# Combine weights spread by DMA instead of by select matmuls, in a macaron FFN–attention–FFN block

## The chip, the cores and the metric

One core of a Trainium2 chip runs the whole program. The time is device time in microseconds (us), the median of several executions. A core has TensorE (PE, with its weight loads listed apart as PEld), VectorE (DVE), ScalarE (ACT), GpSimd (POOL) and SyncE (SP, which here only issues DMAs). Each works through its own list of instructions in order, and semaphores join the lists.

## The reference, cut to what matters

The input x is (16, 256, 128) in fp32, so 4096 tokens of width 128. The block is

    x = x + 0.5 * FFN(layernorm(x))
    x = x + attention(layernorm(x))      # linear attention, 16 heads of 8, 64 random features
    x = x + 0.5 * FFN(layernorm(x))      # the same FFN weights again

The FFN is a mixture of 16 experts of inner width 64, plus one shared expert of inner width 128:

    scores  = sigmoid(x @ gate_kernel) + gate_bias
    (4 groups of 4 experts; the 2 groups with the best top-2 sums stay; of those the top 4 experts)
    combine[n, e] = 2.5 * score / (sum of the 4 kept scores), 0 for the other experts
    inter_e = silu(x @ w_gate[e]) * (x @ w_up[e])
    y       = sum over e of combine[:, e] * (inter_e @ w_down[e])
    y      += (silu(x @ sw_gate) * (x @ sw_up)) @ sw_down

All 16 experts are computed for all tokens. The weight combine[n, e] multiplies inter_e ahead of the down product.

## The kernel before

The tokens go in chunks of 512 (4 tiles of 128), so 8 chunks in each FFN. The FFN works transposed: hidden units on the partitions, 512 tokens along the row. Two experts of width 64 fill 128 partitions, so a chunk has 8 expert pairs and the shared expert, 9 blocks (`BLOCKS`, index j; j = 8 is the shared one). Every product is made in three passes over fp32r operands split into a high and a low part (`three_passes`, L1133): hi·hi, hi·lo, lo·hi.

For block j of a chunk, TensorE (L1176 to L1268) issues in this order: the gate product G (3 matmuls into `pG`), the up product U (3 into `pU`), one select matmul that spreads the combine weights of the pair over 128 partitions into `pC` (L1229), and the down product of block j−3 (3 into `pY`, which sums over all blocks). Ten matmuls of 512 columns for an expert block, nine for the shared one. Small transposes stand between them: of the next-but-one chunk's normalised x (L1142), of the last chunk's y (L1173), the router's logits (L1149) and scores (L1155), and the transposed combine weights of this chunk (L1159), which come after G of block 0.

ScalarE takes silu of G (L579), copies the product to its rounded high part `gated_hi` (L498), and, once in each chunk, loads the sigmoid table, makes the scores of the chunk after next (L524) and loads the silu table again. It copies the transposed combine weights to SBUF in four pieces (`combine_copy`, L526). VectorE multiplies `pC` by silu(G) (L893, into `weighted`), then `pU` by `weighted` (L906, into `gated`), and does the router of the next chunk in 14 small steps placed after the products of blocks 1 to 7. The last two (L869, L871) split the combine weights into a high and a low part. GpSimd makes `gated_lo` (L426). PSUM is full: two banks each for `pG` and `pU`, one each for `pC`, `pY`, `T0`, `T1`; the shared block's G goes to `T0`.

The attention goes in 16 rows of 256 tokens. In each row TensorE transposes 16 stacks of q/k parts (L1303, 128 x 104, fp32 with the identity as moving operand) in two groups of 8.

SyncE issues the loads: x chunk by chunk, each after the one before has landed (L349), four copies of the select matrix (L345), and after the x chunks the attention's weights and 13 small pieces of the random features (L358, L359). In the second FFN it stores each chunk when it is done (L363).

## Time and profile before

| | |
|---|---|
| time, median of 3 runs | 600.47 us (599.51 to 601.11) |
| the profiled execution | 599.05 us, its span 597.2 us |
| mean granted TensorE clock | 0.98 of full |
| PE / PEld / DVE / ACT / POOL busy | 89% / 67% / 69% / 68% / 42% |
| first FFN, attention, second FFN | to about 220 us, to about 405 us, to the end |

Busy shares are averages over all three stages. A 512-column matmul shows as 0.39 us busy although the next one starts 0.23 us after it: matmuls overlap in the pipeline, so TensorE's speed is read from the starts and not from the durations.

### The profile page before, as it was taken

Reading aid. Unit: us, or ns where it says so; the run is one execution under the profiler, and the core shown is the slowest. Engines: PE = TensorE matmul, PEld = TensorE weight load, DVE = VectorE, ACT = ScalarE, POOL = GpSimd, SP = SyncE. Lnnn points to the kernel's source line nnn. Section 1 sums busy time; section 2 is a strip of 40 time slices with the busy share of each in tenths; the row PEclk is TensorE's granted clock in tenths of the full one; section 3 lists DMA queues with packets and bytes.
Section 4 is the critical chain, followed back from the end, with each engine's and each line's share of the span. In section 5 each row is a group of like instructions: output and inputs, shape, how many; then the busy total and the mean of one; then the engine's idle time right before and its main releaser. Section 6 shows DMA issues by size and latency. Waiting matters only on the chain.

```text
span 597.2 us, 11839 instructions
## 1 busy us (share of the span) xinstructions
PE 533.4 (89%) x3280; PEld 402.6 (67%) x3280; DVE 415.0 (69%) x1251; ACT 405.3 (68%) x820; POOL 253.4 (42%) x287
## 2 busy tenths in 40 slices
PE   1399999999999787999999999967999999999996
PEld 0267777777777565666676766645777777777884
DVE  2797887887876643556656566557887887886853
ACT  3568668677756355878788787755768677777563
POOL 2356565466465331212222121212565566474554
PEclk9999999999999897999999999986999999999999
DMA  6400000000000000000000000000000000000001
GB/s 192 118 10 1 1 0 1 0 0 0 1 0 2 1 1 0 2 2 1 0 0 0 0 0 2 1 2 1 2 1 19 18 0 18 18 0 18 19 0 35
DMA packets 5934, 7.22 MB, mean 12 GB/s; under 512 B 904, under 2 KB 5392, under 8 KB 5904
## 3 DMA queue, kind: packets, MB, share of 16 engines
q1 hardware_dynamic: 5472, 5.10, 3.0%
q10 hardware_dynamic: 432, 1.77, 0.8%
q8 instruction: 13, 0.21, 0.1%
q14 instruction: 17, 0.14, 0.1%
HBM read 4.77 MB, written 2.10 MB: 11 GB/s over the span
## 4 chain that ended last, share of the span: by engine, by line
PE 46%; ACT 8%; DVE 6%; issue 4%; POOL 1%; ACTq 0%; POOLq 0%; DVEq 0%
PE T L1303 5%; PE T L1296 4%; PE pU L1351 3%; PE pU L1372 3%; PE pU L1134 2%; PE pG L1134 2%; PE pU L1135 2%; PE pC L1229 2%; PE pU L1136 2%; PE pG L1136 2%; PE pG L1135 2%; PE pY L1134 2%; PE pG L1337 2%; PE pY L1136 2%; PE pY L1135 2%
## 5 line engine op out<-in xcount | busy, mean ns | idle before, releaser
L426 POOL TENSOR_TENSOR gated_lo<-gated,gated_hi 128x512 fp32r<-128x512 f32 x144 | 185.5, 1292 | 144.2 <-ACT gated_hi L498 144.2
L579 ACT ACTIVATE silu_g<-pG 128x512 f32<-128x512 f32 x128 | 76.3, 596 | 83.3 <-PE pG L1136 80.3
L893 DVE TENSOR_TENSOR weighted<-pC,silu_g 128x512 f32<-128x512 f32 x128 | 88.2, 689 | 63.3 <-ACT silu_g L579 35.8
L498 ACT ACTIVATE gated_hi<-gated 128x512 fp32r<-128x512 f32 x144 | 90.0, 625 | 13.5 <-DVE gated L906 12.8
L906 DVE TENSOR_TENSOR gated<-pU,weighted 128x512 f32<-128x512 f32 x128 | 88.5, 691 | 6.8 <-DVE weighted L893 3.1
L1134 PE MATMUL pU<-x_hi,w_hi 128*128 (+1 forms) x144 | 58.7, 408 | 3.1 <-DVE gated L906 3.1
L1134 PE MATMUL pY<-gated_hi,w_hi 128*128 128x512 f32 x144 | 57.0, 396 | 2.9 <-POOL gated_lo L426 2.9
L1135 PE MATMUL pU<-x_lo,w_hi 128*128 (+1 forms) x144 | 57.1, 397 | 0.0
L1136 PE MATMUL pU<-x_hi,w_lo 128*128 (+1 forms) x144 | 56.9, 395 | 0.0
L1136 PE MATMUL pY<-gated_hi,w_lo 128*128 128x512 f32 x144 | 56.6, 393 | 0.0
L1135 PE MATMUL pY<-gated_lo,w_hi 128*128 128x512 f32 x144 | 56.4, 392 | 0.0
L1134 PE MATMUL pG<-x_hi,w_hi 128*128 (+1 forms) x128 | 56.3, 440 | 0.0
L1229 PE MATMUL pC<-combine_t,sel_r 128*128 128x512 f32 x128 | 51.2, 400 | 2.8 <-ACT combine_t L498 2.4
L465 POOL TENSOR_TENSOR X<-X,bout_rows 128x256 f32 (+1 forms) x16 | 11.7, 728 | 94.3 <-DVE X L1044 94.3
L1135 PE MATMUL pG<-x_lo,w_hi 128*128 (+1 forms) x128 | 50.9, 398 | 0.0
L1136 PE MATMUL pG<-x_hi,w_lo 128*128 (+1 forms) x128 | 50.8, 397 | 0.0
L648 ACT ACTIVATE silu_g<-pG 128x512 f32<-128x512 f32 x64 | 38.3, 599 | 11.1 <-PE pG L1337 11.1
L1303 PE MATMUL T<-ident,stack 128*104 128x128 f32 x256 | 34.6, 278 | 10.5 <-DVE stack L1017 9.6
L641 ACT ACTIVATE exp_k<-pG 128x512 f32<-128x512 f32 x64 | 36.1, 593 | 3.1 <-PE pG L1328 3.1
L1303 PEld LDWEIGHTS T<-ident,stack 128*104 128x104 f32 x256 | 28.2, 132 | 13.9 <-issue 12.7
L1134 PEld LDWEIGHTS pU<-x_hi,w_hi 128*128 128x128 f32 x144 | 27.4, 190 | 11.1 <-DVE gated L906 5.4
L1134 PEld LDWEIGHTS pY<-gated_hi,w_hi 128*128 128x128 f32 x144 | 27.2, 189 | 10.8 <-POOL gated_lo L426 3.7
(151 smaller groups left out, 1084.2 us busy)
## 6 DMA issues: line engine op xcount, KB each, us to landing
X<-x_dram SPq DMA_DIRECT2D x8, 256.0 KB, 2.7
out_dram<-X SPq DMA_DIRECT2D x8, 256.0 KB, 2.1
exp_k<-wall_dram ACTq DMA_DIRECT2D x1, 576.0 KB, 5.1
silu_g<-wall_dram ACTq DMA_DIRECT2D x1, 576.0 KB, 6.7
gated<-wall_dram ACTq DMA_DIRECT2D x1, 576.0 KB, 9.7
sel_raw<-pair_sel_dram SPq DMA_DIRECT2D x4, 128.0 KB, 8.0
wqkv_sb<-wqkv_dram SPq DMA_DIRECT2D x1, 192.0 KB, 2.8
rf_raw<-rft_dram SPq DMA_DIRECT2D x12, 2.0 KB
```

Of the source, the lines that this page charges most:

```text
L426: nc.gpsimd.tensor_tensor(gated_lo[:, j % 3], gated[:, j % 3], gated_hi[:, j % 3].bitcast(F32), ALU.subtract).then_inc(gated_lo_done, 1)
L498: return nc.scalar.activation(o, i, ACT.Copy)
L579: nc.scalar.activation(silu_g[:, j % 4], pG[:, j % 2], ACT.Silu).then_inc(silu_done, 1)
L641: nc.scalar.activation(exp_k[:, cols], pG[:, u % 2], ACT.Exp, scale=NF ** -0.5).then_inc(exp_done, 1)
L648: nc.scalar.activation(exp_q[:, u * CT:(u + 1) * CT], pG[:, u % 2], ACT.Exp, scale=NF ** -0.5).then_inc(exp_done, 1)
L893: tt(weighted[:, j % 2], pC[:], silu_g[:, j % 4], ALU.mult).then_inc(s_used, 1)
L906: tt(gated[:, j % 3], up, factor, ALU.mult).then_inc(gated_done, 1)
L1134: nc.tensor.matmul(o, w_h, x_h, start=start, stop=False)
L1135: nc.tensor.matmul(o, w_h, x_l, start=False, stop=False)
L1136: return nc.tensor.matmul(o, w_l, x_h, start=False, stop=stop)
L1229: nc.tensor.matmul(pC[:], sel_r[:, j * P:(j + 1) * P], combine_t[:], start=True, stop=True).then_inc(c_ready, 1)
L1303: last = nc.tensor.transpose(bank[0:STACK, i * BT + t * P:i * BT + (t + 1) * P], stack[:, 2 * QG * t + 2 * s + i, :].bitcast(F32), ident[:])
```

## The change

- The combine weights of a chunk no longer go through select matmuls. TensorE transposes them (now 16 experts x 4 tiles on 64 partitions), ScalarE copies them to SBUF (`cwt`), SyncE writes them to a DRAM buffer (32 KB) and reads them back broadcast, 8 DMAs of 256 KB in four groups, into `cw`: for each pair 128 partitions x 512 tokens.
- The transpose for chunk f+1 stands at block 7 of chunk f; in the first chunk of each FFN it stands after U of block 2. The high/low split of the weights goes.
- The shared expert is block 0, with `pG` and no longer `T0` for its G; the expert pairs are blocks 1 to 8. The freed `pC` is a third bank for U.
- VectorE multiplies U by silu(G) in place in PSUM, then by `cw` into `gated`.
- The router's steps stand one block earlier, some in another order.
- In the attention the 16 stack transposes of each row are matmuls of the fp32r stack with an fp32r identity.

```diff
+        ident_r = sb("ident_r", [P, P], F32R)
-        sel_r = sb("sel_r", [P, PAIRS * P], F32R)
-        combine_t = sb("combine_t", [P, CT], F32R)
+        cwt = sb("cwt", [EXPERTS * TILES, P])
+        cw = sb("cw", [P, PAIRS, CT])
+        combine_rows = nc.dram_tensor("combine_rows", (2, EXPERTS, CT), F32, kind="Internal").ap()
...
+        def block_of(j):
+            return BLOCKS - 1 if j == 0 else j - 1
+        UP_BANKS = (pU[:, 0], pU[:, 1], pC[:])
...
-            for t in range(TILES):
-                sp.dma_start(sel_raw[t * TS:(t + 1) * TS, :], pair_sel[0:TS, :]).then_inc(sel_loaded, 16)
...
+            def spread_weights(f):
+                sp.wait_ge(cwt_ready, f + 1)
+                if f >= 2:
+                    for g in range(PAIRS // 2):
+                        sp.wait_ge(cw_loaded[g], 32 * (f - 1))
+                sp.dma_start(combine_rows[f % 2].rearrange("e (t n) -> (e t) n", t=TILES), cwt[:]).then_inc(cw_written, 16)
+                sp.wait_ge(cw_written, 16 * (f + 1))
+                rows = combine_rows[f % 2].rearrange("(j h) n -> h j n", h=2)
+                for g in range(PAIRS // 2):
+                    pairs = slice(2 * g, 2 * g + 2)
+                    if f >= 1:
+                        sp.wait_ge(gated_done, (f - 1) * BLOCKS + (2 * g + 2 + 1 + Q_CREDIT))
+                    for h in range(2):
+                        sp.dma_start(cw[h * M:(h + 1) * M, pairs, :], rows[h, pairs].partition_broadcast(M)
+                                     ).then_inc(cw_loaded[g], 16)
+            for f in range(CHUNKS + 1):
+                spread_weights(f)
+            for c in range(CHUNKS):
+                if c >= 1:
+                    store(c - 1)
+                if c + 1 < CHUNKS:
+                    spread_weights(CHUNKS + c + 1)
+            store(CHUNKS - 1)
...
+            def weights_copy(f):
                 act.wait_ge(combine_tok_t, f + 1)
+                if not isinstance(f, int) or f > 0:
+                    act.wait_ge(cw_written, 16 * f)
+                copy(cwt[:], T0[0:EXPERTS * TILES, 0:P]).then_inc(cwt_ready, 1)
...
+                        if j == 8 and nxt:
+                            weights_copy(f + 1)
                         act.wait_ge(g_ready, n0 + (j + 1))
+                        if j == 0:
+                            act.wait_ge(gated_done, n0 + (1 - BLOCKS + Q_CREDIT))
+                            nc.scalar.activation(silu_s[:], pG[:, 0], ACT.Silu).then_inc(silu_done, 1)
+                        else:
+                            act.wait_ge(s_used, m0 + (j - 4 + S_CREDIT))
+                            nc.scalar.activation(silu_g[:, (j - 1) % 4], pG[:, j % 2], ACT.Silu).then_inc(silu_done, 1)
+                        if j == 2 and not prev:
+                            weights_copy(f)
...
-            act.wait_ge(sel_loaded, 16 * TILES)
-            copy(sel_r[:], sel_raw[:]).then_inc(small_hi_ready, 1)
...
-                            dve.wait_ge(c_ready, m0 + (j + 1))
-                            tt(weighted[:, j % 2], pC[:], silu_g[:, j % 4], ALU.mult).then_inc(s_used, 1)
+                        dve.wait_ge(silu_done, n0 + (j + 1 + SILU_CREDIT))
+                        dve.wait_ge(u_ready, n0 + (j + 1))
+                        if j == 0:
+                            factor = silu_s[:]
+                        else:
+                            tt(up, up, silu_g[:, (j - 1) % 4], ALU.mult).then_inc(s_used, 1)
+                            dve.wait_ge(s_used, m0 + (j + S_CREDIT))
+                            dve.wait_ge(cw_loaded[(j - 1) // 2], 32 * f + 32)
+                            factor = cw[:, j - 1]
+                        dve.wait_ge(gated_lo_done, n0 + (j + 1 - 3 + QL_CREDIT))
+                        tt(gated[:, j % 3], up, factor, ALU.mult).then_inc(gated_done, 1)
...
+                        gate, up, b = pG[:, j % 2], UP_BANKS[j % 3], block_of(j)
+                        if j >= 2:
+                            pe.wait_ge(silu_done, n0 + (j - 2 + 1 + SILU_CREDIT))
+                        elif prev:
+                            pe.wait_ge(silu_done, n0 + ((0 if j == 0 else -1) + SILU_CREDIT))
...
+                        if prev or j >= 3:
+                            pe.wait_ge(gated_done, n0 + (j - 3 + 1 + Q_CREDIT))
+                        elif j == 2 and f0 > 0:
+                            pe.wait_ge(att_x_added, ROWS)
...
+                        if j == 2 and not prev:
                             transpose_combine(f)
-                            nc.tensor.matmul(pC[:], sel_r[:, j * P:(j + 1) * P], combine_t[:], start=True,
-                                             stop=True).then_inc(c_ready, 1)
+                        if j == 7 and nxt:
+                            if prev:
+                                pe.wait_ge(ffn_x_done, f)
+                            transpose_combine(f + 1)
...
-                        last = nc.tensor.transpose(bank[0:STACK, i * BT + t * P:i * BT + (t + 1) * P],
-                                                   stack[:, 2 * QG * t + 2 * s + i, :].bitcast(F32), ident[:])
+                        last = nc.tensor.matmul(bank[0:STACK, i * BT + t * P:i * BT + (t + 1) * P],
+                                                stack[:, 2 * QG * t + 2 * s + i, :], ident_r[:], start=True, stop=True)
```

## Rows read from the trace of the kernel before

**Rows 1.** Busy time by stretch: length, each engine (instructions), granted clock, DMA share, GB/s.
```profile
50.61:73.64 23.03, 22.52 (x107) 17.68 (x107) 18.94 (x57) 16.97 (x32) 13.16 (x13) 1.00 0.00 1
...
187.24:221.50 34.26, 27.68 (x117) 20.49 (x116) 18.53 (x42) 17.55 (x36) 15.99 (x16) 0.95 0.00 1
291.46:302.05 10.59, 9.87 (x99) 7.04 (x98) 6.46 (x23) 8.46 (x21) 2.28 (x4) 1.00 0.00 0
```
**Rows 2.** Instruction groups by line and shape: busy us, mean ns, idle before and releaser.
```profile
L906 DVE TENSOR_TENSOR gated<-pU,weighted 128x512 f32<-128x512 f32 x128 | 88.5, 691 | 6.8 <-DVE weighted L893 3.1
L1229 PE MATMUL pC<-combine_t,sel_r 128*128 128x512 f32 x128 | 51.2, 400 | 2.8 <-ACT combine_t L498 2.4 <-DVE weighted L893 0.4
L1303 PE MATMUL T<-ident,stack 128*104 128x128 f32 x256 | 34.6, 278 | 10.5 <-DVE stack L1017 9.6 <-DVE qk_r L1021 0.9
L869 DVE CAST combine_s<-combine 128x64 fp32r<-128x64 f32 x16 | 7.1, 441 | 0.1
L871 DVE TENSOR_TENSOR combine_s<-combine,combine_s 128x64 fp32r<-128x64 f32 x16 | 3.6, 226 | 0.6
```
**Rows 3.** Timeline of PE around chunk 4: start us, us, instruction, idle before.
```profile
100.38 0.39 PE L1229 MATMUL pC<-combine_t,sel_r 128*128 128x512 f32 x1
100.61 0.39 PE L1134 MATMUL pY<-gated_hi,w_hi 128*128 128x512 f32 x1
...
119.10 0.39 PE L1136 MATMUL pG<-x_hi,w_lo 128*128 x1
119.74 0.33 PE L1159 MATMUL T<-ident,combine_s 128*128 128x128 f32 x1 [0.25 <-DVE combine_s L871]
120.33 0.50 PE L1134 MATMUL pU<-x_hi,w_hi 128*128 x1 [0.27 <-DVE gated L906]
```
**Rows 4.** Timeline of ACT, blocks 6 to 8 of the same chunk.
```profile
112.86 0.60 ACT L579 ACTIVATE silu_g<-pG 128x512 f32<-128x512 f32 x1 [1.77 <-PE pG L1136]
...
116.88 0.60 ACT L579 ACTIVATE silu_g<-pG 128x512 f32<-128x512 f32 x1
...
117.89 0.59 ACT L582 ACTIVATE silu_s<-T 128x512 f32<-128x512 f32 x1
```
**Rows 5.** Waits of DVE from 50 to 187 us: total us, times, longest.
```profile
DVE weighted L893 <- ACT silu_g L579: 11.8, 8, 1.9
```
**Rows 6.** The page's chain of work that ended last, by line.
```profile
PE T L1303 5%; PE T L1296 4%; PE pU L1351 3%; PE pU L1372 3%; PE pU L1134 2%; PE pG L1134 2%; PE pU L1135 2%; PE pC L1229 2%; PE pU L1136 2%; PE pG L1136 2%; PE pG L1135 2%; PE pY L1134 2%; PE pG L1337 2%; PE pY L1136 2%; PE pY L1135 2%
```
**Rows 7.** DMA issues by line: KB each, median us from issue to landing.
```profile
X<-x_dram SPq DMA_DIRECT2D x8, 256.0 KB, 2.7
out_dram<-X SPq DMA_DIRECT2D x8, 256.0 KB, 2.1
...
sel_raw<-pair_sel_dram SPq DMA_DIRECT2D x4, 128.0 KB, 8.0
```
**Rows 8.** Timeline at the starts of both FFNs.
```profile
25.02 0.80 PE L1134 MATMUL pG<-x_hi,w_hi 128*128 128x512 f32 x1
...
33.04 0.30 SPq L359 DMA_DIRECT2D rf_raw<-norm_sel_dram  x1
...
405.74 0.80 PE L1134 MATMUL pG<-x_hi,w_hi 128*128 128x512 f32 x1
...
408.69 0.48 PE L1159 MATMUL T<-ident,combine_s 128*128 128x128 f32 x1
409.20 1.11 ACT L498 ACTIVATE combine_t<-T 32x128 fp32r<-32x128 f32 x4 [1.14 <-PE T L1159]
410.36 0.80 PE L1229 MATMUL pC<-combine_t,sel_r 128*128 128x512 f32 x1 [1.20 <-ACT combine_t L498]
```
**Rows 9.** Timeline of PE in one attention row.
```profile
296.44 1.05 PE L1303 MATMUL T<-ident,stack 128*104 128x128 f32 x8 [0.60 <-DVE stack L1017]
...
299.69 0.61 PE L1397 MATMUL pC<-wout_sb,on_t 128*128 128x128 f32 x4
```
**Rows 10.** Timeline at the end of the kernel.
```profile
591.60 0.50 PE L1134 MATMUL pY<-gated_hi,w_hi 128*128 128x512 f32 x1 [0.28 <-POOL gated_lo L426]
```

More of the change, by code:

```diff
@@ L145, in macaron_kernel @@
         w_sum = sb("w_sum", [P, TILES])
-        combine = sb("combine", [P, TILES, EXPERTS])
-        combine_s = sb("combine_s", [P, TILES, TS], F32R)
+        combine = sb("combine", [P, TS, TILES])
         wqkv_sb = sb("wqkv_sb", [P, 3 * H])
@@ L223, in macaron_kernel @@
         sfc_ready = sem("sfc_ready")
-        weights_ready = sem("weights_ready")
-        combine_hi_ready = sem("combine_hi_ready")
         combine_ready = sem("combine_ready")
         combine_tok_t = sem("combine_tok_t")
-        combine_t_ready = sem("combine_t_ready")
+        cwt_ready = sem("cwt_ready")
+        cw_written = sem("cw_written")
+        cw_loaded = [sem(f"cw_loaded_{g}") for g in range(PAIRS // 2)]
         g_ready = sem("g_ready")
         u_ready = sem("u_ready")
-        c_ready = sem("c_ready")
         silu_done = sem("silu_done")
@@ L359, in _, with store @@
             sp.dma_start(rf_raw[3 * HG * HD:STACK, :], norm_sel).then_inc(rf_loaded, 16)
-            for c in range(CHUNKS):
+            def spread_weights(f):
[13 more added lines that the diff above has]
+                                     ).then_inc(cw_loaded[g], 16)
+            def store(c):
                 sp.wait_ge(ffn_x_done, CHUNKS + c + 1)
                 sp.dma_start(out_v[c], x_chunk(c)).then_inc(out_stored, 16)
+            for f in range(CHUNKS + 1):
[6 more added lines that the diff above has]
+            store(CHUNKS - 1)
             sp.wait_ge(out_stored, 16 * CHUNKS)
@@ L404, in constants @@
                 steps.link(nc.gpsimd.memset(top[:, :, 0:4], ABSENT))
-                steps.link(nc.gpsimd.memset(combine_t[:].bitcast(F32), 0.0))
                 assert steps.n == ROUTE_CONSTS
@@ L524, in scores @@
                 nc.scalar.activation(scores_t[:], bank[:, 0:P], ACT.Sigmoid).then_inc(scores_ready, 1)
-            def combine_copy(f, c):
+            def weights_copy(f):
                 act.wait_ge(combine_tok_t, f + 1)
-                if isinstance(f, int) and f == 0:
-                    act.wait_ge(const_step, ROUTE_CONSTS)
-                for t in range(TILES):
-                    rows = slice(t * TS, (t + 1) * TS)
-                    last = copy(combine_t[rows, t * P:(t + 1) * P], T0[rows, 0:P])
-                last.then_inc(combine_t_ready, 1)
+                if not isinstance(f, int) or f > 0:
+                    act.wait_ge(cw_written, 16 * f)
+                copy(cwt[:], T0[0:EXPERTS * TILES, 0:P]).then_inc(cwt_ready, 1)
             def weight_hi(k):
@@ L566, in chunk @@
                                 copy(rf_r[:], rf_raw[:]).then_inc(rf_ready, 1)
+                                copy(ident_r[:], ident[:]).then_inc(ident_r_ready, 1)
                             if j == 3:
@@ L590, in chunk @@
                             hi_part(n0 - 1, BLOCKS - 1)
-                        if j == (1 if prev else 2) and nxt2:
+                        if j == 1 and prev and nxt2:
                             ln_apply(c + (ln0 + 2), (c + 2) * CT, c + shift0(f0))
@@ L845, in route_sum @@
                 steps.wait()
-                steps.mark(nc.vector.tensor_reduce(w_sum[:], kept[:], AX_X, ALU.add))
+                steps.mark(nc.vector.tensor_reduce(w_sum[:], top[:, :, 4:8], AX_X, ALU.add))
             def route_guard(f, steps):
@@ L859, in route_weights @@
                 steps.wait()
-                nc.vector.scalar_tensor_tensor(combine[:], kept[:], SCALE, per_tile(w_sum[:]), ALU.mult,
-                                               ALU.mult).then_inc(weights_ready, 1)
-            def route_split(f, steps):
-                dve.wait_ge(weights_ready, f + 1)
                 if not isinstance(f, int) or f > 0:
                     dve.wait_ge(combine_tok_t, f)
-                nc.vector.tensor_copy(combine_s[:, :, 0:EXPERTS], combine[:]).then_inc(combine_hi_ready, 1)
-                dve.wait_ge(combine_hi_ready, f + 1)
-                tt(combine_s[:, :, EXPERTS:2 * EXPERTS], combine[:], combine_s[:, :, 0:EXPERTS].bitcast(F32),
-                   ALU.subtract).then_inc(combine_ready, 1)
+                nc.vector.scalar_tensor_tensor(combine[:, 0:EXPERTS].rearrange("p e t -> p t e"), kept[:], SCALE,
+                                               per_tile(w_sum[:]), ALU.mult, ALU.mult).then_inc(combine_ready, 1)
             def ffn(f0, ln0):
@@ L1158, in transpose_combine @@
                 pe.wait_ge(combine_ready, f + 1)
-                nc.tensor.transpose(T0[:, 0:P], combine_s[:].rearrange("p t s -> p (t s)").bitcast(F32),
+                if isinstance(f, int) and f == 0:
+                    pe.wait_ge(combine_padded, 16)
+                nc.tensor.transpose(T0[:, 0:P], combine[:].rearrange("p e t -> p (e t)"),
                                     ident[:]).then_inc(combine_tok_t, 1)
```

90 lines of the change are left out of this document (25 added, 65 removed).

## Prediction, written before the changed kernel was run

> **What bounds the kernel now.** I read the busy shares first, then cut the span at the sixteen combine transposes, which mark the chunks. A steady chunk lasts 23.03 us, with PE busy in 22.52 of it, DVE in 18.94, ACT in 16.97 and POOL in 13.16, at full clock [rows 1]. That busy PE is real: in the PE timeline one 512-column matmul starts 0.23 us after the other (100.38, 100.61), and this goes on through the blocks; 89 of them at 0.2275 are 20.25 us, and the other 2.8 us are the small transposes, the logits and the chunk boundary [rows 3]. At the boundary the last pass of G starts at 119.10, the combine transpose at 119.74 and U only at 120.33: from 119.33 to 120.33, 1.0 us, PE does one small transpose and otherwise waits for the weights and for DVE [rows 3]. DVE is no free resource: it has 4.1 us idle in a chunk, and nearly half of that, 11.8 us over six chunks, is a wait for silu [rows 5]. It comes from the table loads: silu of block 6 starts at 112.86, that of block 7 only at 116.88, 4.02 us later [rows 4]. In the attention a row lasts 10.59 us, PE 9.87 busy, ACT 8.46 [rows 1]; the stack transposes (L1303) have the largest single share of the chain that ended last, 5% [rows 6]. So both stages are bound by PE's issue, with DVE second in the FFN.
>
> **Select matmuls removed.** There are 128 [rows 2], 8 a chunk, all on PE's path: 8 x 0.2275 = 1.82 us a chunk.
>
> **The boundary.** The transpose of the weights moves to block 7 of the chunk before, where it costs its issue, about 0.15 us (0.1 and the slower start of the matmul behind it), so 1.0 becomes 0.15: 0.85 gained. By then its input is ready: DVE's weights step stands at block 5. New is that block 0 uses the `pG` bank of block 8 just before it. From the start of silu(6): silu(8) started 5.03 us later [rows 4] and now stands behind one copy of the weights (a quarter of the 1.11 us of the four pieces [rows 8], 0.28), so it ends at 5.03 + 0.28 + 0.60 = 5.9. PE wants the bank at two blocks of nine matmuls (4.1), the transpose (0.15 to 0.25), U(8) and down(5) (1.37), less 0.1 between G and silu: 5.6. I charge 0.4 for it with the semaphore. A steady chunk then gains 1.82 + 0.85 − 0.4 = 2.25 and lasts 20.8 us.
>
> **Does DVE hold that pace?** It loses the cast (0.44) and the split (0.23) [rows 2]: 18.94 − 0.67 = 18.27 us of 20.8, with the same seventeen large products. No row has DVE writing PSUM. From below the in-place product costs what it costs now, 691 ns [rows 2]; from above, if read and write of the bank alternate, another 0.53 us (512 elements at the pace of a 691-ns product, less its fixed part). I take zero more, because matmul passes that add to a bank are spaced like passes that overwrite it, 0.2275 us for 512 columns [rows 3], more than twice DVE's rate. A chunk's DVE work is uneven (router, statistics, x_lo), so it falls behind by about 2 us up to block 5. U(j+3) needs `gated(j)` 4.1 us, and the down product 2.5 us, after it could be ready, so this lag hides. ACT (16.97, less 1.1, plus 0.28) and POOL (13.16) have room.
>
> **The way over DRAM.** Copy done 5.4 us after the start of silu(6); write, taken as the 2.1 us of a store, though it is only 32 KB; two issues of 0.4; a read of 256 KB, 2.7 [rows 7]: the first group is there at 5.4 + 2.1 + 0.8 + 2.7 = 11.0. DVE wants it for its second product of block 1 at 10.2 if it kept no lag, and at about 11.9 with its own lag from the late silus. So it is just in time, and 0.8 late at worst, inside the 2.5 us above. The other groups have two blocks (4.1 us) each for 512 KB. SP has nothing else between, save a store in the second FFN, issued at block 5. DMA carries 2 MB in 20.8 us, where it moves next to nothing now [rows 1].
>
> **The other chunks.** The two chunks without a successor's x (no table loads) gain 1.82 + 0.85 = 2.65 each. The last chunk of the first FFN takes 34.26 us with its tail and the first steps of the attention, and PE is busy in only 27.68 of it [rows 1]; its waits for other engines swallow part of a gain: 2.0, between 0.8 and 2.7. The last of the second FFN gains 2.65 less its tail: the last block is now an expert pair with two products. The last down product, at 591.60, waits 0.28 us for POOL [rows 10], which was working off the block before; the second product adds 0.69 ahead of it, 0.3 of that beside POOL's work, so 0.35 is lost: 2.3.
>
> **The starts of the FFNs.** Now PE waits early: G at 405.74, transpose at 408.69, copy of 1.11 us, select matmul at 410.36 [rows 8], all at half clock (0.80 us for a first matmul). Afterwards it runs G, U of blocks 0 to 2 first, then the transpose, and has G3, U3, down(0), four transposes and G4, about 3.2 us, before U4 needs the product of block 1, which needs `cw`. The chain from the transpose is 0.7 (copy) + 2.1 + 0.8 + 2.7 + 0.7 (product) = 7.0, so 3.8 us of stall, and 1.3 more until hi and lo parts of block 1 are made. In the first FFN, G starts at 25.02; two blocks' worth at the lower clock and one at the higher put the transpose near 31.2 and the copy's end near 31.9. SP must first get through its 13 small loads, the last issued at 33.04 [rows 8]; with three select loads fewer ahead of the x loads I put that between 31 and 33.3, so the stall is 2.6 to 4.0 and 1.3. Against it stand eight select matmuls (1.82) and the wait now there (transpose 408.69 to select matmul 410.36, 1.7, and some tenths behind it, in each). Counted through: a loss of 0.6 and 0.7 us, 1.3 together, with bounds of 4 lost and 2 gained in all.
>
> The clock speaks against the stall: the stretch in which PE idles 6.6 us has a mean granted clock of 0.95 [rows 1], so some 3.4 of its 34.26 us are at the lower level of 1.2 GHz, 1.7 us lost. The Trainium skill (TensorE: Matmul & The Clock Gate, Part 1) says the throttled state is the default and activity lifts it. By that rule each start would lose another 1.7 us, 3.4 in all; the trace agrees that waits bring it down. I leave this to the range, because in the second start PE is at the lower level now too.
>
> **The attention.** Eight stack transposes take 1.05 us with a single one at 0.278 [rows 2, 9]: (1.05 − 0.278)/7 = 0.110 apart. In fp32r the identity's 128 columns should stream in half of that: 512 columns in fp32r take 0.2275 [rows 3], so 128 take 0.057. Then the weight load decides. No row has an fp32r load beside so short a matmul. Nearest: the projection's matmuls, each behind a plain load of 128 columns of `on_t`: four take 0.61 [rows 9], with one at about 0.28 again, so 0.11 apart; scaled to 104 columns, 0.09. So the gain is between 0 (the load, longer than now, ends last) and 0.053 each. I take 0.02, from the nearest row. With 16 in each of 16 rows: 5.1 us, at most 13.6. By the Trainium skill (same page, Part 2, LDWEIGHTS) a load takes its columns over 1.2 GHz, 87 ns for 104; an estimate of mine from it is 0.023 each and 5.9 us.
>
> **The sum.** 10 steady chunks x 2.25 = 22.5; 2 x 2.65 = 5.3; last chunks 2.0 + 2.3 = 4.3; starts −1.3; attention 5.1. Together 35.9. The profiled execution took 599.05 us, so 563.2; the median of the runs is 1.4 above it: 564.6.
>
> **Rivals.**
> *DVE becomes the bound.* If the in-place product costs up to 0.53 us more, DVE needs 18.27 + 8 x 0.53 = 22.5 us a chunk, and a steady chunk gains 0.5 and not 2.25. Ten chunks give 17.5 less, the others some 5 less: 587. For it: DVE's wait for silu stays, and the new wait for `cw` stands ahead of the router's steps. Against: the spacing of accumulating passes.
> *The broadcast comes late (slower than before).* The loads in the crowd at the start took 8.0 us to land [rows 7]. If the first group took that in every chunk, `cw` would be there at 16.4 after silu(6), 4.5 us after DVE wants it; PE stalls at U4 and at down(1), 3.1 us together, and DVE, 18.27 + 4.5, sets 22.8 or more: 23.4 us a chunk against 23.03, and both starts lose another 5.3. With the attention's 5 us that is 607. It decides from about 7.5 us of landing, or 9.6 for write and read; against it, the group runs alone, while the loads of 8.0 us stood among the first weights and x.
> *The attention gives all it can.* At 0.053 each it is 13.6 us and not 5.1: 556.
>
> **How the numbers follow.** Forecast case (PE still bounds, 558 to 576): 0.70. DVE bounds (576 to 592): 0.15. Late broadcast: 0.06. More from the attention, or no stall at the boundary (550 to 558): 0.09. The range takes the lower case nearly whole, and the half of the DVE case: 551 to 583, which also holds starts with 5 us more loss and an attention with nothing gained (575). This kernel's measurement tells 0.3%, 1.8 us, from no change. Faster 0.93, within it 0.02, slower 0.05.
>
> **What would show it.** Chunk marks 20.8 us apart in the steady stretch; a wait of U or G at each boundary under half a microsecond on silu; DVE busy near 88% of a chunk; the in-place product at about 690 ns; `cw` reads landing in about 3 us and DVE's waits for them under 1 us except at the two starts, where PE stalls once for 3 to 4 us and once for 1.3; stack transposes 0.09 us apart and rows near 10.3 us. The prediction is wrong if the in-place product is over 900 ns, if DVE waits for DMA over 2 us in each chunk, or if the marks are over 22 us apart.

## The result and the profile after the change

The changed kernel takes 591.9 us, the median of four runs (591.3 to 594.6), where the kernel before takes 600.7 in the same session: a ratio of 0.987, 95% interval 0.983 to 0.990. It is faster, by 1.3%, but by some 9 us and not by the 36 of the forecast, and outside its range. The profiled execution is the longest of the four (594.6; span 592.8, clock 0.96), so the two traces differ by 4.4 us only. Its length is seen where the attention starts: from 218 to 230 us its granted clock is 0.57, where the kernel before has 0.96, and its first two groups of stack transposes stand 12.65 us apart, where the kernel before has 10.27. The profiled execution of the kernel before (599.05) is in turn 1.6 under its median.

Where it went is seen in the y transposes of the first and the last chunk of both feed-forward parts. Before the change they stand at 62.47, 221.53, 444.01 and 593.34; this is TensorE's timeline of the kernel after (start, us, instruction, idle before; `...` stands for lines left out, here and below):

```profile
66.66 0.60 PE L1194 MATMUL T<-ident,y_sb 128*128 128x128 f32 x4
...
221.10 1.08 PE L1194 MATMUL pY<-ident,y_sb 128*128 128x128 f32 x4
...
445.61 0.60 PE L1194 MATMUL T<-ident,y_sb 128*128 128x128 f32 x4
...
588.83 0.63 PE L1194 MATMUL T<-ident,y_sb 128*128 128x128 f32 x4 [0.78 <-ACT y_sb L531]
```

The first chunk ends 4.2 us late, the other seven win 4.6, the attention with the first chunk of the second part loses 2.0 (the low clock just named is in it), and the last seven win 6.1: 4.5 in all, which is the difference of the spans. The combine transposes of the steady chunks stand 22.38 us apart in the first part and 22.2 in the second, against 23.03 before [rows 1] and 20.8 in the forecast. One steady chunk after (busy time by stretch, columns as in [rows 1]):

```profile
97.27:119.65 22.38, 20.80 (x101) 16.11 (x100) 17.98 (x54) 16.22 (x30) 13.16 (x14) 1.00 0.43 95
```

The page of the kernel after, groups that answer to [rows 2] and DMA issues that answer to [rows 7]:

```profile
L919 DVE TENSOR_TENSOR pU<-pU,silu_g 128x512 f32<-128x512 f32 x80 | 55.8, 697 | 40.2 <-ACT silu_g L613 30.1
L925 DVE TENSOR_TENSOR gated<-pU,cw 128x512 f32<-128x512 f32 x80 | 55.3, 692 | 34.8 <-DMA cw<-combine_rows 17.2
...
L1153 PE MATMUL pY<-gated_hi,w_hi 128*128 128x512 f32 x144 | 60.0, 416 | 12.0 <-POOL gated_lo L459 11.0
...
L1312 PE MATMUL T<-ident_r,stack 128*104 128x128 f32 x256 | 31.2, 267 | 10.4 <-DVE stack L1036 9.6
...
cw<-combine_rows SPq DMA_DIRECT2D x128, 256.0 KB, 5.6
...
combine_rows<-cwt SPq DMA_DIRECT2D x16, 32.0 KB, 1.8
```

TensorE now has 20.80 us of work in 22.38: it has become an engine that waits 1.6 us per chunk, where it waited 0.5. No other engine is full either, so the reader has to look for a chain through several. The in-place product costs 697 ns, as the plain one did. A cw read lands 5.6 us after its issue in the median, twice the 2.7 that I had taken; the first of a group of eight takes 3.6, the last 7.1.

**The ring.** These are ScalarE, SyncE's queue, VectorE and TensorE of the kernel after, between the silu of block 7 in one chunk and in the next:

```profile
98.13 0.60 ACT L613 ACTIVATE silu_g<-pG 128x512 f32<-128x512 f32 x1
...
99.14 0.26 ACT L531 ACTIVATE cwt<-T 64x128 f32<-64x128 f32 x1
...
116.49 0.60 ACT L613 ACTIVATE silu_g<-pG 128x512 f32<-128x512 f32 x1 [2.24 <-PE pG L1155]
117.11 1.28 ACT L557 ACT_TABLE_LOAD   x1
118.40 0.28 ACT L557 ACTIVATE scores_t<-T 128x128 f32<-128x128 f32 x1
118.57 0.62 ACT L531 ACTIVATE gated_hi<-gated 128x512 fp32r<-128x512 f32 x1
119.21 1.28 ACT L613 ACT_TABLE_LOAD   x1
120.51 0.60 ACT L613 ACTIVATE silu_g<-pG 128x512 f32<-128x512 f32 x1
...
99.42 0.48 SPq L373 DMA_DIRECT2D combine_rows<-cwt  x1
101.23 5.14 SPq L382 DMA_DIRECT2D cw<-combine_rows  x8
...
98.76 0.70 DVE L919 TENSOR_TENSOR pU<-pU,silu_g 128x512 f32<-128x512 f32 x1 [2.47 <-ACT silu_g L613]
...
101.56 0.86 DVE L773 BATCH_NORM_STATS2 stats<-X 128x6 f32 x4
...
105.99 0.69 DVE L925 TENSOR_TENSOR gated<-pU,cw 128x512 f32<-128x512 f32 x1 [0.73 <-DMA cw<-combine_rows]
106.60 1.03 DVE L832 TENSOR_TENSOR g_wins<-g_sum 128x64 f32<-128x64 f32 x1
...
114.33 0.68 DVE L793 TENSOR_TENSOR x_lo<-T,x_hi 128x512 f32 x1
...
115.06 0.42 PE L1168 MATMUL T<-xt_sb,gk 128*32 128x128 f32 x8 [0.66 <-DVE x_lo L793]
```

Silu 7 starts at 98.13. Two ways lead from there to VectorE's first product with `cw` at 105.99. One is VectorE's own queue: it idled 2.47 us for this silu, starts its product at 98.76 and then works through two blocks and the statistics. The other is the broadcast: ScalarE copies the weights at 99.14, the write is issued at 99.42, the reads from 101.23 on, and the first pair has landed at 105.97. The broadcast is the later one; VectorE waits 0.73 us for it. From there on both are one way. VectorE is busy but for 0.15 us up to x_lo at 114.33, the low part of the next-but-one chunk's x; the logits wait for that and start at 115.06. Behind them in TensorE's queue stands gate product 6, whose silu starts at 116.49, and behind this stand two table loads, the scores and a high part, so the next silu 7 starts at 120.51. From silu 7 to the write 1.29, to the landing 6.55, to the logits 9.09, to silu 6 1.43, to silu 7 4.02: 22.38 us, exactly the chunk. A chain that closes on itself sets the pace, though each engine in it has idle time. It is no accident of this chunk: in every chunk of both parts but one the first product with `cw` starts within 0.1 us of the landing (in that one 0.4 us after it), and in all but the two first chunks this is after a wait of 0.7 to 1.9 us. What VectorE's own way would give without the wait is not read off so easily, as the next runs show.

### The profile page after: what moved, and what is told of

The parts are those of the page before. It is cut to its first block, busy times and chain, and to the rows that moved or that the text cites. A ratio compares the mean times of both kernels' runs of the same rounds, so it can differ in the third digit from the quotient of the medians.

```text
span 592.8 us, 11580 instructions
## 1 busy us (share of the span) xinstructions
PE 512.4 (86%) x3152; PEld 384.9 (65%) x3152; DVE 395.1 (67%) x1219; ACT 390.9 (66%) x772; POOL 252.4 (43%) x286
## 4 chain that ended last, share of the span: by engine, by line
PE 32%; issue 8%; DVE 8%; ACT 7%; DMA 5%; POOL 1%; SPq 0%; DVEq 0%; ACTq 0%; POOLq 0%
PE T L1312 5%; PE T L1305 4%; DMA cw<-combine_rows 3%; PE pU L1360 3%; PE pU L1381 3%; PE pG L1346 2%; PE pG L1337 2%; ACT L557 2%; DMA combine_rows<-cwt 2%; ACT exp_k L673 1%; DVE pU L919 1%; PE pG L1153 1%; PE pC L1406 1%; PE pG L1155 1%; PE pG L1154 1%
## 5 line engine op out<-in xcount | busy, mean ns | idle before, releaser
L919 DVE TENSOR_TENSOR pU<-pU,silu_g 128x512 f32<-128x512 f32 x80 | 55.8, 697 | 40.2 <-ACT silu_g L613 30.1
L925 DVE TENSOR_TENSOR gated<-pU,cw 128x512 f32<-128x512 f32 x80 | 55.3, 692 | 34.8 <-DMA cw<-combine_rows 17.2
L1153 PE MATMUL pG<-x_hi,w_hi 128*128 (+1 forms) x144 | 65.2, 453 | 3.3 <-ACT silu_g L613 3.3
L1153 PE MATMUL pU<-x_hi,w_hi 128*128 (+1 forms) x96 | 39.0, 407 | 8.6 <-DVE gated L925 8.6
L1312 PE MATMUL T<-ident_r,stack 128*104 128x128 f32 x256 | 31.2, 267 | 10.4 <-DVE stack L1036 9.6
L1155 PE MATMUL pU<-x_hi,w_lo 128*128 (+1 forms) x96 | 38.9, 405 | 0.0
L1154 PE MATMUL pU<-x_lo,w_hi 128*128 (+1 forms) x96 | 38.8, 404 | 0.0
L1153 PEld LDWEIGHTS pG<-x_hi,w_hi 128*128 128x128 f32 x144 | 28.1, 195 | 15.8 <-issue 10.0
L1312 PEld LDWEIGHTS T<-ident_r,stack 128*104 128x104 f32 x256 | 29.0, 184 | 13.5 <-issue 12.5
L919 DVE TENSOR_TENSOR pC<-pC,silu_g 128x512 f32<-128x512 f32 x48 | 33.2, 693 | 5.4 <-PE pC L1155 5.4
```

The costliest lines, as they stand in the source:

```text
L919: tt(up, up, silu_g[:, (j - 1) % 4], ALU.mult).then_inc(s_used, 1)
L925: tt(gated[:, j % 3], up, factor, ALU.mult).then_inc(gated_done, 1)
L1153: nc.tensor.matmul(o, w_h, x_h, start=start, stop=False)
L1154: nc.tensor.matmul(o, w_h, x_l, start=False, stop=False)
L1155: return nc.tensor.matmul(o, w_l, x_h, start=False, stop=stop)
L1312: last = nc.tensor.matmul(bank[0:STACK, i * BT + t * P:i * BT + (t + 1) * P], stack[:, 2 * QG * t + 2 * s + i, :], ident_r[:], start=True, ...
```

## The experiments

All medians are of four runs, or ten for the last kernel. The kernel before took 599.7 to 600.7 in these sessions, so the times can be compared across them to about 1 us. "Marks" are the distances of the combine transposes in the steady chunks of the first part.

| kernel | us | ratio to before, 95% | marks |
|---|---|---|---|
| changed | 591.9 | 0.983 to 0.990 | 22.38 |
| constant weights | 578.9 | 0.962 to 0.973 | 22.26 |
| constant, with the traffic | 580.6 | 0.966 to 0.973 | 22.27 |
| constant at the starts only | 580.7 | 0.965 to 0.971 | 22.38 |
| statistics early, low part first | 592.3 | 0.985 to 0.990 | 22.39 |
| no table switch | 579.0 | 0.962 to 0.967 | 21.22 |
| statistics and rstd early | 586.0 | 0.975 to 0.984 | 21.9 |
| constant, no switch | 569.1 | 0.945 to 0.950 | 21.21 |
| no switch, statistics early | 573.9 | 0.953 to 0.958 | 20.50 |
| combine early at the starts | 584.8 | 0.970 to 0.977 | 22.38 |
| the three edits together | 566.4 | 0.939 to 0.948 | 20.5 |
| combine early, shared block last | 626.8 | 1.040 to 1.046 | 24.1 to 25.7 |
| fp32 stack transposes | 594.8 | 0.988 to 0.993 | 22.40 |
| before, no switch | 591.7 | 0.985 to 0.989 | 22.33 |
| before, both edits | 599.1 | 0.997 to 1.000 | 23.07 |

My first theory was that VectorE's lag makes the losses and that its statistics are the part to move; the rival was the late broadcast. The ring above was read later, after the first four runs, and in its first form it had VectorE's own way only.

**Constant weights.** One tile loaded at the start stands for every block of `cw`, so this kernel leaves out the real weights; the write, the reads and their waits are gone.

```diff
-                            dve.wait_ge(cw_loaded[(j - 1) // 2], 32 * f + 32)
-                            factor = cw[:, j - 1]
+                            dve.wait_ge(cwc_loaded, 16)
+                            factor = cwc[:]
```

> Leaves out the real combine weights: one 128x512 tile loaded at the start stands for every cw block, so there is no write to DRAM, no read back and no wait for one; routing, combine transpose and cwt copy are still done. My theory (the steady loss is the vector engine's lag, which starts at the late silu of block 7 and at two products in block 8; the broadcast adds only its 0.7 us wait): steady marks 22.35 -> about 21.9, the starts give back about 5 us each, in all about 578 us. Rival (the late broadcast is what holds the steady chunks): marks 20.8 to 21.0, in all about 566 us.

578.9 us, as forecast, but by another split: the marks hardly moved (22.26), so nearly all of the 13 us is won at the two starts. The cw wait of 0.73 per chunk went and 0.55 of it came back elsewhere. The busy times of one chunk, and one step of VectorE with GpSimd's beside it:

```profile
90.61:112.87 22.26, 20.83 (x100) 16.11 (x99) 18.53 (x54) 16.22 (x30) 13.18 (x14) 1.00 0.00 0
```
```profile
99.67 1.32 DVE L809 TENSOR_TENSOR g_eq<-g_sum 128x64 f32<-128x64 f32 x1
...
98.38 2.53 POOL L438 TENSOR_TENSOR gated_lo<-gated,gated_hi 128x512 fp32r<-128x512 f32 x2
```

VectorE is busy 18.53 us and not 17.98, with the same 54 instructions. Two router steps (g_wins and g_eq, 0.2 us each when GpSimd is idle) take 0.48 and 1.32 beside GpSimd's low parts, together 0.56 more than the 1.03 and 0.21 of the changed kernel. So the broadcast is the later of two ways that lie close together: without it the steady chunks last nearly as long (0.12 less), because the other way has grown.

**The same with the traffic.** The write and the eight reads are issued and land, but nobody multiplies by them.

> As the constant kernel (real weights left out of the products), but the write and the eight reads of every chunk are still issued and land; nobody but SyncE waits for them. My theory: the traffic costs nothing by itself, within 1.5 us of the constant kernel. Rival (the reads' traffic into SBUF slows the engines): steady marks near 22.35 again and a time above 585 us.

580.6 us (578.4 to 583.0 against 577.4 to 583.7): no difference that these runs can tell, and marks of 22.27. 2 MB per chunk at 96 GB/s cost the engines nothing that shows.

**Constant at the starts.** `if prev` around the two lines: only chunks 0 and 8 use the tile.

> Only the first chunk of each feed-forward part multiplies by the constant tile instead of its real weights (left out there); the other 14 chunks are as in the changed kernel. Both theories: the pause of 4.6 us and the down wait of 0.6 us at each start go. By my sum 592 - 2 x 5.2 = 581.5 us, and up to 2 us more per start if the lower clock after the pause goes with it (578). If the pause were covered by something else that is late: 589 or more. Steady marks 22.35 as before in every theory.

580.7 us: the two starts cost 11.3 us. TensorE's pauses for the first product with cw are 8.6 of them (4.6 and 4.0), the rest follows from them. This is the start of the changed kernel, TensorE, VectorE and SyncE's queue, answering to [rows 8]:

```profile
40.41 0.61 PE L1153 MATMUL pU<-x_hi,w_hi 128*128 128x512 f32 x1 [4.63 <-DVE gated L925]
42.43 0.79 PE L1153 MATMUL pY<-gated_hi,w_hi 128*128 128x512 f32 x1 [0.56 <-POOL gated_lo L459]
...
39.67 0.69 DVE L925 TENSOR_TENSOR gated<-pU,cw 128x512 f32<-128x512 f32 x1 [8.29 <-DMA cw<-combine_rows]
...
32.40 0.53 SPq L373 DMA_DIRECT2D combine_rows<-cwt  x1
34.24 5.18 SPq L382 DMA_DIRECT2D cw<-combine_rows  x8
```

The write is issued at 32.40, the reads from 34.24 on, and VectorE can use the first pair at 39.67. From 30 to 50 us the granted clock is 0.83 in this kernel and 1.00 in the one without the pause, so some 6.8 us (20 x 0.17 / 0.5) run at the lower level of 1.2 GHz. That would be 3.4 us lost, but a part of it falls into other waits: the first chunk ends 6.5 us sooner without the pauses (60.15 against 66.66), and 5.2 of that are the two waits shown. By the Trainium skill (TensorE: Matmul & The Clock Gate, Part 1) the slow level is the default and activity lifts it, and the two traces agree in direction.

**Statistics early, low part first.** `j == 8` becomes `j == 6` in VectorE's step, and GpSimd's low part of block 8 moves ahead of rstd and shift.

> Whole computation. The vector engine takes the statistics of chunk c+3 behind block 6, where it idles 2.5 us for the silu of block 7, and not behind block 8; GpSimd takes the low part of the last block ahead of rstd and shift. My theory: the down wait (about 0.8 us) and the logits wait (about 0.7 us) of each steady chunk go, marks 22.35 -> 21.0 to 21.4, in all 580 to 584 us. Rival (the late broadcast holds the steady chunks): nothing changes on the path, marks 22.2 to 22.35, in all 590 to 592 us.

592.3 us and marks of 22.39, about what the rival had named: a miss for my theory in this form. The waits that it named did shrink (low part 11.0 to 3.9 us over the kernel, x_lo 6.0 to 2.3), and a new one took their place. Waits of TensorE (total, times, longest):

```profile
PE T L1161 <- ACT xn L538: 14.9, 12, 2.1
...
PE pY L1153 <- POOL gated_lo L459: 3.9, 6, 1.4
```

rstd came behind the low part, the normalised x behind rstd, and the x transposes waited. The swap of the two on GpSimd was my mistake; it also hid the edit of the statistics. From this trace and from that of the constant kernel I read the ring, and from here on it is the theory, against the late reads as the rival. Set against each other like this the two are not a clean pair, since in the changed kernel the ring runs through the reads.

**No table switch.** The scores' sigmoid as 0.5 tanh(x/2) + 0.5.

```diff
-                nc.scalar.activation(scores_t[:], bank[:, 0:P], ACT.Sigmoid).then_inc(scores_ready, 1)
+                nc.scalar.activation(scores_t[:], bank[:, 0:P], ACT.Tanh, scale=0.5).then_inc(scores_ready, 1)
...
-                   gb_rows[:].unsqueeze(1)..., ALU.add)
+                   0.5, gb_half[:].unsqueeze(1)..., ALU.mult, ALU.add)
```

> Whole computation; the scores' sigmoid is written as 0.5 tanh(x/2) + 0.5, the half and the sum on the vector engine with the bias, so ScalarE loads no table between silu 6 and silu 7 and back. New theory, read from the constant kernel's trace: a steady chunk is a ring, from silu 7 over the vector engine's queue to x_lo (16.1 us), the logits and gate product 6 on TensorE (1.5), silu 6, table, scores, a high part, table, silu 7 on ScalarE (4.67): 22.26 in all, and it came to 22.22. Without the two loads of 1.28 the ring is 19.7, below TensorE's own 20.8: marks 20.8 to 21.2, in all 576 to 580 us. Rival (the late cw reads hold the chunk): the vector engine waits for cw what it no longer waits for silu 7, marks 22.0 or more, in all over 588 us.

579.0 us and marks of 21.22: inside the time that the ring said, and at the upper edge of its marks. ScalarE over blocks 6 and 7:

```profile
111.73 0.60 ACT L615 ACTIVATE silu_g<-pG 128x512 f32<-128x512 f32 x1 [2.11 <-PE pG L1160]
112.22 0.27 ACT L559 ACTIVATE scores_t<-T 128x128 f32<-128x128 f32 x1
112.38 0.63 ACT L533 ACTIVATE gated_hi<-gated 128x512 fp32r<-128x512 f32 x1
113.80 0.60 ACT L615 ACTIVATE silu_g<-pG 128x512 f32<-128x512 f32 x1 [0.79 <-PE pG L1160]
```

Silu 7 follows silu 6 by 2.07 us and not by 4.02, and ScalarE even has to wait for TensorE before it. The ring is not open yet: TensorE still waits 0.5 us per chunk for x_lo, and VectorE 0.4 to 1.0 for `cw`.

**Statistics and rstd early.** Statistics behind block 6, rstd and shift ahead of the low part of block 6 in the same chunk, where GpSimd idles.

> Whole computation. Statistics of chunk c+3 behind block 6, and GpSimd takes their rstd and shift in the same chunk, ahead of the low part of block 6 (in the run before they came behind the low part of block 8, and x's transposes then waited 1.2 us for them). By the ring of 22.26: the statistics' 1.24 us leave it, marks 21.0 to 21.4, in all 578 to 583 us. Rival (late cw reads): the vector engine waits that much longer for cw (1.5 to 2 us and not 0.7), marks 22 or more, in all over 588 us.

586.0 us, marks 21.9: between the two. VectorE in a steady chunk of it:

```profile
104.45 0.69 DVE L929 TENSOR_TENSOR gated<-pU,cw 128x512 f32<-128x512 f32 x1 [1.42 <-DMA cw<-combine_rows]
105.06 0.21 DVE L836 TENSOR_TENSOR g_wins<-g_sum 128x64 f32<-128x64 f32 x1
```

VectorE came to `cw` earlier and waited longer, 1.1 to 1.4 us in a steady chunk of the first part where the changed kernel has 0.7 to 1.4, and the product again starts 0.02 to 0.08 us behind the landing. So the rival is right in this: the ring runs through the reads, and the statistics stood on the other way. What the edit won is the router step behind the product, which takes 0.21 us where it took 1.03, because GpSimd's low parts no longer come behind rstd. From the landing to the end of x_lo it is 8.22 us in the chunk shown, in place of 9.04; the pair landed 6.97 us behind the write's issue and not 6.55, so this chunk lasts 21.98 us and not 22.38.

**Constant, no switch.** Both edits of that name.

> Leaves out the real combine weights (the constant tile as in the constant kernel) and has no table switch. The price of the reads once the ring is open: by the ring theory marks at TensorE's 20.8 to 21.0 in both, so it lies only the start stalls (12 us) below the kernel without the table switch, 564 to 567 us. Rival: the reads then hold the steady chunks, and this one is 20 us or more below it.

569.1 us, 2 above what I expected. This kernel leaves out the real weights too. The marks are 21.21, as with the real reads (21.22). Again VectorE's two router steps take longer without the waits for `cw`, 1.8 us together in place of 1.4 to 1.6, so this shows that taking the reads away wins nothing here, and not that they lie off the ring. The 9.9 us between the two kernels are the starts.

**No switch, statistics early.**

> Whole computation, both edits: no table switch, statistics and rstd early. Ring theory: TensorE is already the bound without the switch, so the second edit adds at most 3 us, 574 to 578 us. Rival: what is left is the vector engine's queue, and the edits add up: 566 to 572 us.

573.9 us. I had TensorE as the bound without the switch already; it still waited 0.5 us per chunk for x_lo. Now it waits for nothing, and VectorE's wait for `cw` is at most 0.5 us in a steady chunk: here the ring is open and the reads are covered. One steady chunk of it:

```profile
92.98:113.49 20.51, 20.51 (x100) 16.12 (x99) 18.65 (x55) 13.45 (x28) 13.18 (x13) 1.00 0.47 104
```

**Combine weights early at the starts.**

```diff
-                        if j == 2 and not prev:
+                        if j == 0 and not prev:
                             transpose_combine(f)
```

and the same for ScalarE's copy; SyncE spreads chunk 0 ahead of the random features' loads.

> Whole computation; the changed kernel with one edit: in the first chunk of each feed-forward part TensorE transposes the combine weights behind block 0 and not behind block 2 (they are ready at 27.1 and were transposed at 31.7), ScalarE copies them behind the first silu, and SyncE spreads them ahead of the random features' loads. Read: the first cw reads land 3.3 to 3.5 us earlier, and TensorE's pause of 4.6 us at each start shrinks to about 1. By that alone 592 - 2 x 3.5 = 585; if the lower clock behind the pause goes with it, 582 to 584. Rival (the reads at the start are late for another reason, such as other loads in the queues): under 2 us, 589 or more. Steady marks 22.35 as before.

584.8 us. The weights were ready on VectorE long before TensorE took them; TensorE and VectorE now:

```profile
27.49 0.41 PE L1182 MATMUL T<-ident,combine 128*128 128x128 f32 x1
...
36.12 0.50 PE L1155 MATMUL pU<-x_hi,w_hi 128*128 128x512 f32 x1 [0.45 <-DVE gated L927]
38.13 0.50 PE L1155 MATMUL pY<-gated_hi,w_hi 128*128 128x512 f32 x1 [1.05 <-POOL gated_lo L460]
...
35.38 0.69 DVE L927 TENSOR_TENSOR gated<-pU,cw 128x512 f32<-128x512 f32 x1 [4.14 <-DMA cw<-combine_rows]
```

The pause of 4.63 us is 0.45, and 7 of the 11.3 us of the starts come back. The rest stays in these two waits, in one of 2.2 us for x_lo shortly behind (1.8 in the kernel with the constant) and in a granted clock of 0.91 between 30 and 50 us.

**All three.**

> Whole computation; no table switch, statistics and rstd early, combine weights early at both starts. The edits act in different places and should add: 573.9 - 7 to 10 = 564 to 567 us, marks 20.5. Rival (the pause at the start only moves to the next late thing, as the low part's wait did): 570 or more.

566.4 us, 25.5 less than the changed kernel: the edits add. It beats both kernels. That it is 1.8 us from the time that I had forecast for the change alone is chance: two of the edits have nothing to do with the change, and the table switch cost the kernel before something too (below).

**Shared block last again.** `block_of(j)` returns `j`, so that cw is needed at block 0.

> Whole computation; as the run with the combine weights early, but the shared block last again, so that cw is needed at block 0. The reads' cover of one block (about 2.3 us) is gone: the vector engine's wait for cw of 0.7 us per chunk becomes about 3, and it lies in the ring, so marks 22.35 -> 24 to 24.6 and the time 25 to 35 us over that run. Rival (the ring has room, or block 8 with one product gives it back): within 5 us of it.

626.8 us, 42 over the run with the combine weights early, more than I expected. VectorE's wait for `cw` is 2.8 to 3.9 us in a chunk of the first part behind the first. VectorE's waits over the kernel (total, times, longest):

```profile
DVE gated L927 <- DMA cw<-combine_rows: 58.6, 16, 6.6
```

So the block order is the part of the change without which the broadcast would have made it slower. The rival of my forecast that ends on the slower side was one block away.

**fp32 stack transposes.**

> Whole computation; the changed kernel with the stack transposes of attention in fp32 against ident again. My forecast gave this part 5.1 us (256 transposes, 0.02 each): 597 us. The traces' rows (10.57 us each before, 10.39 after) say 14 x 0.18 = 2.5: 594.5 us.

594.8 us: the identity in fp32r gives 2.9 and not 5.1. Eight of them in the two kernels, fp32r first:

```profile
290.38 0.87 PE L1312 MATMUL T<-ident_r,stack 128*104 128x128 f32 x8
```
```profile
298.51 1.04 PE L1312 MATMUL T<-ident,stack 128*104 128x128 f32 x8
```

**The kernel before, without the switch, and with both edits.**

> Whole computation; the kernel before the change with the scores' sigmoid as 0.5 tanh(x/2) + 0.5, so without the two table loads per chunk. Ring theory: before the change TensorE itself was the bound (22.5 busy of 23.04), the switch was hidden, and at most the 0.54 us of idle per chunk goes: marks 22.5 or more, 594 to 600 us. Rival (the switch cost the kernel before as much as the changed one, so the change's shortfall has another cause): marks 21.9, 585 to 589 us.

> Whole computation; the kernel before the change without the table switch and with the statistics and rstd early. Against the changed kernel with the same two edits (marks 20.5, 573.9 us) it prices the change where no ring holds it. Forecast of mine for the change in a steady chunk: 1.82 of select matmuls plus 0.85 at the boundary less 0.4 = 2.25; so marks 22.5 to 22.8, 592 to 598 us. If the boundary's 0.85 was no cost of its own: marks 22.3.

```profile
95.11:117.44 22.33, 22.33 (x108) 17.64 (x107) 18.91 (x57) 14.30 (x30) 13.29 (x14) 1.00 0.00 0
```

The first: 591.7 us, between the two expectations. Without the switch TensorE is busy all of its 22.33 us; so the late silu cost the kernel before 0.7 us per chunk, and the changed one 1.16 (22.38 to 21.22). The second: 599.1, marks of 23.07, and so above the 592 to 598 and the 22.5 to 22.8 that I expected; here the statistics behind block 6 cost the 0.7 again. The trace shows where. These are VectorE and TensorE of that kernel:

```profile
116.89 0.88 DVE L749 BATCH_NORM_STATS2 stats<-X 128x6 f32 x4
...
119.75 0.23 DVE L878 TENSOR_TENSOR combine_s<-combine,combine_s 128x64 fp32r<-128x64 f32 x1
119.89 0.69 DVE L913 TENSOR_TENSOR gated<-pU,silu_s 128x512 f32<-128x512 f32 x1
...
120.63 0.50 PE L1143 MATMUL pU<-x_hi,w_hi 128*128 x1 [0.22 <-DVE gated L913]
```

In the kernel before, the split of the combine weights and the last products of a chunk stand behind block 6 in VectorE's queue, and TensorE needs both at the chunk boundary. The statistics now stand ahead of them. The combine transpose starts at 120.14 and U 0.49 us behind it, where with the switch alone gone it is 0.03 (117.44 and 117.47); the down product behind U waits for a low part, another 0.26. The changed kernel needs no weights at its boundary.

What the change is worth therefore depends on what else is in the two kernels. As they are, it is 0.66 us per steady chunk of the first part and 8.8 in all; both without the switch 1.11 (22.33 − 21.22) and 12.7; both with both edits, the comparison that this run was made for, 2.56 (23.07 − 20.51) and 25.2. For TensorE's own work I take the two kernels in which TensorE is full, the kernel before without the switch and the changed one with both edits: 22.33 − 20.51 = 1.82 us per chunk, 591.7 − 573.9 = 17.8 in all. These two differ in the statistics' place as well.

## Why the prediction was wrong

- **The step that failed** is the one under "Does DVE hold that pace?": "so this lag hides". I had added up VectorE's work (18.27 of 20.8) and granted it the slack of the up banks and of the down product. But the lag does not only end in those two; it delays x_lo, with it the logits, with them everything behind them in TensorE's queue, and by the two table loads the next silu 7. It comes back to where it began. The same slack was granted to the late first group of `cw` ("inside the 2.5 us above"), and it fails in the same way: a product of block 1 that is late, by VectorE or by the reads, makes x_lo late. I had read both ends of this, the 4.02 us between silu 6 and 7 [rows 4] and VectorE's 11.8 us of waits for it [rows 5], and did not close the chain. Its price: 22.38 against 20.8, 1.6 us in ten chunks. The run without the table loads (21.22) and the run with the statistics moved as well (20.50) show it. The broadcast is a part of this ring in the changed kernel, by 0.7 us or more the later of the two ways to block 1; but with constant weights the chunk is only 0.12 shorter, so a faster broadcast alone would not have given the forecast.
- **Select matmuls, 1.82 a chunk:** agrees to the hundredth with the difference of the two kernels in which TensorE is full. In the changed kernel as it is, 0.65 to 0.8 a chunk arrives.
- **Boundary, 0.85 less 0.4:** the idle there was no fixed cost of the boundary but VectorE's lateness met there. It vanishes in the kernel before without the table switch, where the boundary is untouched, and comes back when the statistics stand ahead of the weights. From the kernel before to the changed one with both edits it is 23.04 − 20.51 = 2.53, more than my 2.25; of that 1.82 is TensorE's work, and 0.71 is what the kernel before wins without the switch. The wait for silu at the boundary is 0.29 in the changed kernel, so the 0.4 was near.
- **The in-place product:** taken at 691 ns, measured 697. The first rival, VectorE as the bound at 587 us, names a time nearer to the result than mine, by a mechanism that did not occur: no product was slower.
- **The way over DRAM:** write 1.8 us where I had 2.1; read 5.6 where I had 2.7. Part of that is the group: they are issued 0.65 us apart and land 1.15 apart (median). But the first of a group takes 3.6 already, and why is open. In the steady chunk shown the first pair came 0.73 late, in others up to 1.9, where I had said 0.8 at worst, and behind a VectorE that was late itself.
- **The starts:** I had a loss of 1.3 us in all, from pauses of about 5 in each and nearly as much gained against them. The pauses were 4.6 + 0.6 in the first; with what follows from them the two starts cost 11.3. In the first start they and what follows cost 6.5, where I had some 4.6; without them the first y transpose stands 2.3 us ahead of before, where I had set some 4 against the pause. Both terms were off by nearly 2, and the first chunk lost 4.2 where I had 0.6.
- **The attention, 5.1:** measured 2.9. The spacing is (0.87 − 0.267)/7 = 0.086, as taken (0.09), but a row became only 0.18 shorter (10.57 to 10.39) for 16 transposes that together save 0.36 (two groups of eight, 1.05 to 0.87). Half of it arrives; which wait takes the other half was not tried.
- **Chunks without a successor, 2.65 each:** 21.32 to 20.16 and 21.33 to 20.69 between the transposes. TensorE's waits in these stretches are now for y_sb (0.2 and 0.8) and for silu (0.2 in each); the stretches do not cover quite the same blocks, since the transpose has moved from block 0 to block 7.

With 0.7 x 10 from the steady chunks, 2.9 from the attention, some 4 in the last two chunks of each part (9.6 in the forecast) and some 6 lost at the starts, the small result has its reason. Most of what was missing, 15.5 of some 27 us, is the steady chunks.

## What to carry to other kernels

When work is taken off the busiest engine, follow the next latest thing once around the loop until it reaches itself: the sum along that ring is the new period, and no busy share shows it, because every engine in it has idle time. A wait that "hides" in slack hides only if nothing behind it in the same queue feeds the next turn. Moving a step within one queue moves its wait to whoever reads the step displaced, so look there first.

When two ways end close together, taking one away shows little, whichever it is. Look for who waits for whom in every turn, and not only at the time that is won.

A broadcast over DRAM costs a steady chunk little if a block of other work covers its landing (here with one block the product still waited 0.7 to 1.9 us, and without that block 2.8 to 3.9), and costs its latency at every place where the pipeline starts; there the order of the producer's steps matters more than the transfer.

## What the runs showed of the hardware

- **A table load with no drain to be seen.** Each load takes 1.28 us, and the activation behind it starts within 0.02 us (117.11 + 1.28 = 118.39, next at 118.40); the load itself starts 0.02 us behind the end of the silu ahead of it (116.49 + 0.60). The Trainium skill (ScalarE: Activation LUTs, What ACT_TABLE_LOAD costs) gives 1283 ns for the load, which agrees, and a drain of about 1380 ns with it, 2.66 us per switch; here the measurement decides, 1.28. Tanh needs no load between silus, as the rows without a switch show.
- **VectorE blocked by GpSimd.** Small comparisons of SBUF tensors took 1.32 us (g_eq, constant weights) and 1.03 (g_wins, changed kernel) in place of 0.21, beside GpSimd's low part of 1.3. The Trainium skill (SBUF — State Buffer, SBUF: two separate sides) has the shared port pair as a lock held for a whole instruction, and these rows agree: g_eq ended at 100.99, the low part beside it at 100.91. The products that read a PSUM bank kept their 0.69 us beside the same low parts.
- **Landing in a group.** 256 KB reads landed 2.7 us after the issue when each was the only one of its queue (X, plain rows) and 3.6 to 7.1 as the first to the last of eight that are broadcast over 64 partitions; SyncE issued these 0.65 us apart, and they landed 1.15 us apart in the median.
